# Two closing stages of a four-layer graph network: transposes one tile behind, finishing work behind the last scores

## The chip, the cores and the metric

The kernel runs on the 8 cores of one Trainium2 chip. Each core takes one of the 8 batch elements (1024 nodes with 128 features) and runs the same program; nothing passes between cores. The metric is the device time of one execution in microseconds (us), which the slowest core sets. A core has five engines that run their own instruction streams and meet at semaphores: PE (matrix products and transposes), DVE (vector), ACT (activation functions and copies), POOL (GpSimd) and SP (which issues the DMAs here).

## The reference

Four layers, each added to its input: a masked multi-head attention (L0) and three graph-attention layers. The change touches the last of them, L3, which holds two attentions: one without a mask, 256 wide ("fc" in the kernel), and one with the adjacency as its mask, 128 wide ("hand").

```python
def _gat(inp, adj_mask, W, a):
    h = jnp.matmul(inp, W)
    f1 = jnp.matmul(h, a[:F_, 0])
    f2 = jnp.matmul(h, a[F_:, 0])
    e = jax.nn.leaky_relu(f1[:, :, None] + f2[:, None, :], ALPHA)
    if adj_mask is not None:
        e = jnp.where(adj_mask[None, :, :] > 0, e, NEG_INF)
    att = jax.nn.softmax(e, axis=2)
    return jax.nn.elu(jnp.einsum('bij,bjf->bif', att, h))
# L3, with x already layer-normed and cut at 0
out = jax.nn.relu(jnp.matmul(x, mlp1_w) + mlp1_b)
residual = out
out = _gat(jax.nn.relu(out), None, W_fc, a_fc)
out = jax.nn.elu(out) + residual
out = jax.nn.relu(jnp.matmul(out, mlp2_w) + mlp2_b)
residual = out
out = _gat(jax.nn.relu(out), adj, W_hand, a_hand)
out = jax.nn.elu(out) + residual
return jax.nn.relu(out)
```

## The kernel before

The 1024 nodes are 8 tiles of 128 rows (t = 0 to 7), or 4 pairs of tiles (p = 0 to 3). Every engine's order is written out by hand: a class for each stage has one short method for each step and engine (`vector_g`, `scalar_exp2`, `tensor_gT`, ...), and a method for each engine (`vector`, `scalar`, `tensor`) that calls them in the order in which they are issued. An engine runs its instructions in that order and stands still at a wait until its semaphore is there.

**Unmasked stage (class `Fc`).** The weights of all 1024 x 1024 pairs are written by DVE in 16 instructions (L571, tile `clip_high`), in two halves of 512 columns, the first for tiles 0 to 3. Then, for tile t:

- PE sums over the nodes (`tensor_weigh`, L673, 8 products in 16 instructions).
- DVE divides (`vector_v`, L592 and L596); ACT takes exp (`scalar_exp1`, L634); DVE cuts it at 1 (`vector_cut`, L602); ACT takes exp again (`scalar_exp2`, L639); DVE makes g (`vector_g`, L608).
- PE transposes g (`tensor_gT`, L682) and DVE adds the residual to it (`vector_g2T`, L614).

For a pair p the second linear layer follows: PE `tensor_mlp2` (L692), ACT `scalar_o2T` (L643). From its result the hand stage's inputs are made in a block of three steps on PE: `hand.tensor_s2` (L233), `tensor_nat` (L699, a transpose back) and `hand.tensor_H` (L244). ACT copies them out in `hand.scalar_s2` (L254), `scalar_o2` (L648) and `hand.scalar_H` (L258). The products of `tensor_s2` and `tensor_H` share one PSUM bank for p = 0 to 2, so H waits until ACT has copied s2 out:

```python
if self.kind == "hand" and p < self.own:
    pe.wait_ge(self.s2_made, p + 1)
```

In the loop of `Fc.tensor`, step t issues weigh(t), gT(t-2), and then mlp2 of pair (t-4)/2 at even t, or the block of pair (t-5)/2 at odd t. ACT's step t has exp1(t), exp2(t-1), and o2T or the three copies of the same pairs. Four more steps drain the pipeline.

**Hand stage (class `Gat`, kind "hand").** It starts with `vector_max` of tile 0 (L273), which waits for the s2 of all four pairs. For tile t:

- DVE: `vector_max` (L273), `vector_shift` (L281), `vector_scores` (L289 and L293).
- ACT: `scalar_exp` (L352); PE transposes its result (`tensor_turned`, L403); ACT copies that out (`scalar_evacuate`, L359); PE weighs (`tensor_weigh`, L426); ACT takes exp and relu of the sum (`scalar_outs`, L368 and L369).
- The finishing work: DVE cuts (`vector_cut`, L326), ACT takes exp (`scalar_exp2`, L376), POOL adds the residual (`gpsimd_rest`, L446), DVE adds twice (`vector_finish`, L318 and L321), the second time into x. SP stores x in pairs of tiles.

DVE's loop issues the cut of tile t-3 and the finish of tile t-4 behind the scores of tile t; ACT's loop has evacuate(t-1), outs(t-2) and exp2(t-3) behind exp(t).

Of the kernel before, what the change touches and what calls it, by code (L numbers as in the profile page):

```python
# [16 lines left out]
ALU = mybir.AluOpType  # L17
ACT = mybir.ActivationFunctionType
# [5 lines left out]
NT = N // P  # L24
PAIRS = NT // 2
# [3 lines left out]
HALF = 512  # L29
HALF_TILES = HALF // P  # L30
# [134 lines left out]
class Gat:  # L165
# [158 lines left out]
    def vector_cut(self, dve, t):  # L324
        dve.wait_ge(self.out_made, t + 1)
        dve.tensor_scalar(self.m["ev"][:, t, :], self.m["ev"][:, t, :], 1.0, None, ALU.min).then_inc(self.cut_made, 1)  # L326

    def vector(self, dve, before, after):

        for t in range(NT + 6):  # L330
            if t < NT:
                self.vector_max(dve, t)
                self.vector_shift(dve, t)
                self.vector_scores(dve, t)
            if 1 <= t <= NT:
                self.vector_rden(dve, t - 1)
            if self.kind == "hand" and 0 <= t - 3 < NT:
                self.vector_cut(dve, t - 3)
            lag = 4 if self.kind == "hand" else 3
            before(t - lag)  # L340
            if 0 <= t - lag < NT:
                self.vector_finish(dve, t - lag)
            after(t - lag)
# [26 lines left out]

    def scalar_exp2(self, act, t):

        if self.kind == "hand":
            act.wait_ge(self.cut_made, t + 1)
            ev = self.m["ev"][:, t, :]
            act.activation(ev, ev, ACT.Exp, bias=self.w["minus1"][:]).then_inc(self.exp2_made, 1)  # L376

    def scalar(self, act, early, late):

        for t in range(NT + 7):  # L380
            if t < NT:
                self.scalar_exp(act, t)
            if 0 <= t - 1 < NT:
                self.scalar_evacuate(act, t - 1)
            if t < NT:
                early(t)
            if 0 <= t - 2 < NT:
                self.scalar_outs(act, t - 2)
            if t >= NT:
                early(t)  # L390
            if 0 <= t - 3 < NT:
                self.scalar_exp2(act, t - 3)
            late(t)


# [54 lines left out]
class Fc:  # L450
# [105 lines left out]
    def vector_factors(self, dve):  # L556
        dve.wait_ge(self.H_made, NT)
        dve.tensor_reduce(self.f2max[:], self.H[:, :, 0], AX_X, ALU.max).then_inc(self.f2max_made, 1)
        dve.wait_ge(self.G_made, 1)
        dve.tensor_scalar(self.mG[:, 0:1], self.G[:], -STEEP, None, ALU.mult).then_inc(self.mG_made, 1)  # L560
        dve.tensor_scalar(self.mG[:, 1:2], self.G[:], -SLOPE, None, ALU.mult).then_inc(self.mG_made, 1)
        for k in range(2):
            half = slice(k * HALF, (k + 1) * HALF)
            dve.wait_ge(self.F_made, k + 1)
            dve.tensor_scalar(self.F_row[:, half], self.F_row[:, half], 1.0, None, ALU.min).then_inc(self.F_cut, 1)
        dve.wait_ge(self.ED_made, 2)
        for k in range(2):
            dve.wait_ge(self.F_cut, k + 1)
            half = slice(k * HALF, (k + 1) * HALF)
            for j in range(NT):  # L570
                dve.tensor_scalar(self.prT[:, j, half], self.F_row[:, half], self.E[:, j:j + 1], self.D[:, j:j + 1],  # L571
                                  ALU.max, ALU.mult).then_inc(self.prT_made, 1)
# [44 lines left out]

    def vector(self, dve):
        self.vector_factors(dve)
        for t in range(NT + 3):  # L620
            if 0 <= t - 1 < NT:
                self.vector_cut(dve, t - 1)
            if 0 <= t - 3 < NT:
                self.vector_g2T(dve, t - 3)
            if 0 <= t - 2 < NT:
                self.vector_g(dve, t - 2)
            if t < NT:
                self.vector_v(dve, t)
# [21 lines left out]

    def scalar(self, act, hand):
        self.scalar_factors(act)
        for t in range(NT + 4):
            if t < NT:
                self.scalar_exp1(act, t)
            if 0 <= t - 1 < NT:
                self.scalar_exp2(act, t - 1)
            p = (t - 4) // 2
            if 0 <= p < PAIRS and t % 2 == 0:
                self.scalar_o2T(act, p)  # L660
            p = (t - 5) // 2
            if 0 <= p < PAIRS and t % 2 == 1:
                hand.scalar_s2(act, p)
                self.scalar_o2(act, p)
                hand.scalar_H(act, p)

    def tensor_weigh(self, pe, t):
        if t >= 4:
# [32 lines left out]

    def tensor(self, pe, hand):
        pe.wait_ge(self.w["ones_made"], 1)
        for t in range(NT + 4):
            if t < NT:
                self.tensor_weigh(pe, t)
            if 0 <= t - 2 < NT:
                self.tensor_gT(pe, t - 2)
            p = (t - 4) // 2
            if 0 <= p < PAIRS and t % 2 == 0:  # L710
# [650 lines left out]
def program(nc, x_in, adj_in, adjT_in, first_in, later_in, out):  # L1361
    with ExitStack() as ctx:
# [52 lines left out]
        hand = Gat(c, "hand", 2, "hand", x, x3, x4, None, gat_ps((7, 7), last=(1, 2)), w, nbias, shared, fc.o2T, fc.o2T_made)  # L1415
# [44 lines left out]
        @block.gpsimd  # L1460
        def _(pool):
            att.gpsimd(pool, norm1)

            pool.wait_ge(x1, NT)
            pool.memset(fc.H[:, :, W2 + 1:W2 + 2], 1.0).then_inc(w["ones_made"], 1)
            for t in range(NT):
                norm2.gpsimd_rstd(pool, w["minus_half"], t, t + 1)
            for t in range(NT):
                norm3.gpsimd_rstd(pool, w["minus_half"], t, t + 1)
            fc.gpsimd_G(pool)  # L1470
            for t in range(NT):
                hand.gpsimd_rest(pool, t, fc.o2m1, fc.o2_made, t // 2 + 1)

        @block.vector
        def _(dve):
# [33 lines left out]
        def _(act):  # L1509
# [160 lines left out]
```

## Time and profile before

| what | value |
|---|---|
| median of 3 runs | 271.97 us (271.83 to 272.43) |
| the profiled execution, its own time | 272.24 us |
| span of its slowest core (core 0) | 270.4 us; the other cores 267.7 to 269.0 us |
| busy on core 0 | PE 230.8 us (85%), DVE 196.6 (73%), ACT 159.4 (59%), POOL 40.3 (15%) |
| unmasked stage from its first weigh (190.01) to the end of the last (226.15), core 0 | 36.14 us: PE busy 35.11, DVE 16.98, ACT 7.05 |
| from there to the hand stage's first DVE instruction (234.97) | 8.82 us: PE 6.54, DVE 2.89, ACT 4.74 |
| from there to exp of the last tile (259.91) | 24.94 us: PE 20.84, DVE 24.50, ACT 18.50, POOL 3.35 |
| from there to the last write of x (268.19) | 8.28 us: PE 5.42, DVE 4.01, ACT 6.09, POOL 1.48 |

All figures are of one profiled execution, on its slowest core where none is named. An instruction is written with its line in the source (L273), its engine, and the tiles that it writes and reads. Busy shares are of the whole span; the two stages that the change touches are the last 80 us of it. The difference between an execution's own time and its span (1.84 us) lies around the span.

### The profile page before, as it was taken

What the parts mean: (1) busy time and instruction counts of PE and PEld (TensorE: products, weight loads), DVE (VectorE), ACT (ScalarE), POOL (GpSimd) and SP (SyncE); (2) the same over time, 40 slices, a digit from 0 to 9 for tenths busy, and PEclk for the clock granted to TensorE, in tenths of its full rate; (3) what the DMA queues carried; (4) which work ended last, traced back from release to release, by engine and by line L of the source; (5) the groups of instructions that cost most, each with busy time, mean ns of one, the idle gap of its engine ahead of it and who ended that gap; (6) DMA issues with size and microseconds to landing.
All of it is one profiled execution on the core that took longest, in us unless ns stands there. A gap on an engine that the chain in (4) does not pass through costs nothing.

```text
span 270.4 us, 4651 instructions; the slowest of 8 cores (267.7 to 270.4 us)
## 1 busy us (share of the span) xinstructions
PE 230.8 (85%) x1678; PEld 175.1 (65%) x1678; DVE 196.6 (73%) x496; ACT 159.4 (59%) x279; POOL 40.3 (15%) x69
## 2 busy tenths in 40 slices
PE   7889998899986977988959989996899988689883
PEld 7644223344533956878839978874788876479873
DVE  1798899989998878999559997301944324399963
ACT  2278796899647544976745866365012133459893
POOL 2500950000010230023210133100000000001211
PEclk9999999999999599999998999999599999999999
DMA  6896342134000000000000000000000000000001
GB/s 124 245 325 199 140 158 78 25 133 158 0 2 1 0 4 0 0 4 0 4 0 0 2 0 1 2 0 0 0 2 0 0 0 1 0 4 0 22 19 39
DMA packets 4758, 11.44 MB, mean 42 GB/s; under 512 B 384, under 2 KB 2432, under 8 KB 4608
## 3 DMA queue, kind: packets, MB, share of 16 engines
q1 hardware_dynamic: 4736, 11.16, 13.7%
q8 instruction: 13, 0.21, 0.3%
q14 instruction: 9, 0.07, 0.1%
HBM read 10.63 MB, written 0.52 MB: 41 GB/s over the span
## 4 chain that ended last, share of the span: by engine, by line
PE 41%; DVE 31%; issue 15%; ACT 10%; POOL 1%; DVEq 0%; POOLq 0%; ACTq 0%
PE psum L673 11%; DVE gat_y L273 9%; DVE att_wt L1132 4%; DVE gat_t L289 4%; ACT att_wt L1030 3%; PE psum L960 3%; PE psum L426 3%; PE psum L537 3%; PE psum L1000 2%; PE psum L983 2%; PE psum L927 2%; PE psum L988 2%; PE psum L520 1%; PE psum L403 1%; PE psum L233 1%
## 5 line engine op out<-in xcount | busy, mean ns | idle before, releaser
L1132 DVE SCALAR_TENSOR_TENSOR att_wt<-att_wt,clip_high 128x1024 f32<-128x1024 f32 x32 | 40.1, 1296 | 2.8 <-ACT att_wt L1030 2.6
L1030 ACT ACTIVATE att_wt<-psum,bounds 128x1024 f32<-128x1024 f32 x32 | 34.0, 1116 | 5.7 <-PE psum L960 5.6
L673 PE MATMUL psum<-fc_H,clip_high 128*128 128x257 f32 x128 | 31.7, 407 | 3.4 <-DVE clip_high L571 3.4
L403 PE MATMUL psum<-ident,gat_pr 128*128 128x128 f32 x192 | 25.8, 277 | 7.8 <-ACT gat_pr L352 7.8
L426 PE MATMUL psum<-gat_H,gat_prT 128*128 128x128 f32 x256 | 31.9, 278 | 0.1
L673 PEld LDWEIGHTS psum<-fc_H,clip_high 128*128 128x128 f32 x128 | 26.0, 206 | 7.9 <-issue 3.7
L136 POOL TENSOR_TENSOR ln_rstd<-ln_var_eps,minus_half 128x1 f32<-128x1 f32 (+2 forms) x21 | 18.6, 887 | 82.6 <-DVE ln_var_eps L123 82.5
L426 PEld LDWEIGHTS psum<-gat_H,gat_prT 128*128 128x128 f32 x256 | 29.9, 192 | 0.7 <-ACT gat_prT L359 0.2
L403 PEld LDWEIGHTS psum<-ident,gat_pr 128*128 128x128 f32 x192 | 20.9, 141 | 11.2 <-ACT gat_pr L352 11.1
L352 ACT ACTIVATE gat_pr<-gat_t,gat_shift 128x1024 f32<-128x1024 f32 x16 | 18.4, 1149 | 15.7 <-DVE gat_shift L293 8.5
L359 ACT ACTIVATE gat_prT<-psum 128x1024 f32<-128x1024 f32 x24 | 24.2, 1007 | 0.0
L273 DVE CUSTOM_DVE_ANT_0 gat_y<-gat_s2row,nbias 128x1024 f32<-128x1024 f32 x16 | 19.4, 1215 | 4.2 <-ACT gat_s2row L254 4.2
L634 ACT ACTIVATE fc_ev<-fc_v 128x256 f32<-128x256 f32 x8 | 3.3, 416 | 30.4 <-DVE fc_v L596 30.4
L289 DVE SCALAR_TENSOR_TENSOR gat_t<-gat_s2row,gat_H,gat_y 128x1024 f32<-128x1024 f32 x16 | 20.4, 1278 | 0.0
L960 PE MATMUL psum<-att_qT,att_kT 32*128 32x256 f32 (+1 forms) x192 | 18.3, 480 | 1.9 <-ACT att_wt L1030 1.9
L983 PE MATMUL psum<-att_wt,att_vn 128*32 128x256 f32 (+1 forms) x192 | 17.1, 458 | 1.3 <-DVE att_wt L1132 1.1
L988 PE MATMUL psum<-att_wt,att_hot 128*32 128x512 f32 x128 | 16.7, 593 | 0.0
L960 PEld LDWEIGHTS psum<-att_qT,att_kT 32*128 32x128 f32 x192 | 8.3, 183 | 12.1 <-ACT att_wt L1030 9.2
L446 POOL TENSOR_TENSOR gat_part<-gat_rv,fc_o_less 128x128 f32<-128x128 f32 x8 | 4.8, 604 | 75.4 <-ACT gat_rv L369 75.4
L426 PE MATMUL psum<-hand_H,gat_prT 128*128 128x128 f32 x128 | 15.8, 278 | 0.0
L426 PEld LDWEIGHTS psum<-hand_H,gat_prT 128*128 128x128 f32 x128 | 14.8, 192 | 0.3
L141 DVE TENSOR_SCALAR y<-x,ln_mean_var,ln_rstd 128x128 f32<-128x128 f32 x28 | 9.3, 378 | 6.1 <-POOL ln_rstd L136 6.0
(163 smaller groups left out, 413.2 us busy)
## 6 DMA issues: line engine op xcount, KB each, us to landing
adj<-in_adjT SPq DMA_DIRECT2D x8, 512.0 KB, 8.1
adj<-in_adj SPq DMA_DIRECT2D x8, 512.0 KB, 3.3
later<-in_later SPq DMA_DIRECT2D x1, 1420.0 KB, 14.5
x<-in_x SPq DMA_DIRECT2D x2, 256.0 KB, 3.4
out_x<-x SPq DMA_DIRECT2D x4, 128.0 KB, 1.8
first<-in_first SPq DMA_DIRECT2D x1, 257.0 KB, 5.2
```

The lines of the kernel that those rows point to most:

```text
L136: pool.tensor_tensor(self.rstd[:, t0:t1], self.var_eps[:, t0:t1], minus_half[:, t0:t1], ALU.pow).then_inc(self.rstd_made, t1 - t0)
L273: dve.tensor_tensor_reduce(self.m["y"][:, t % 2, :], self.s2row[:], self.nbias[:, t, :], 0.25, LOWEST, ALU.subtract, ALU.max, self.u[:, t: ...
L289: dve.scalar_tensor_tensor(out=self.m["t"][:, t % 2, :], in0=self.s2row[:], scalar=self.H[:, t, MINUS_S1:MINUS_S1 + 1], in1=self.m["y"][:, ...
L359: act.activation(self.m["prT"][:, t % 2, :], self.turned(t), ACT.Copy).then_inc(self.prT_made, 1)
L403: last = pe.transpose(self.turned(t)[:, j * P:(j + 1) * P], self.m["pr"][:, t % 3, j * P:(j + 1) * P], self.w["ident"])
L426: last = pe.matmul(self.acc(t), self.m["prT"][:, t % 2, j * P:(j + 1) * P], self.H[:, j, 0:F], start=(j == 0), stop=(j == NT - 1))
L673: last = pe.matmul(self.acc(t), self.prT[:, j, t * P:(t + 1) * P], self.H[:, j, 1:W2 + 2], start=(j == 0), stop=(j == NT - 1))
L960: last = pe.matmul(self.scores[:, h, s * width:(s + 1) * width], self.qkT["k"][own, c * P:(c + 1) * P], self.qkT["q"][own, start:start + w ...
L983: pe.matmul(ctx[h * D:(h + 1) * D, cols], self.vn[:, c, h * D:(h + 1) * D], self.wt[:, u % WT_RING, h, cols], start=True, stop=True, tile_ ...
L988: last = pe.matmul(self.sums[h * D:(h + 1) * D, :], self.hot[:, QC - 1 - i:QC - 1 - i + D], self.wt[:, u % WT_RING, h, :], start=(i == 0), ...
L1030: act.activation(self.wt[:, u % WT_RING, 2 * p:2 * p + 2, :], self.scores[:, 2 * p:2 * p + 2, :], ACT.Exp, bias=self.w["minus_clip"][:], s ...
L1132: dve.scalar_tensor_tensor(out=wt, in0=wt, scalar=LOWEST_WEIGHT, in1=high, op0=ALU.max, op1=ALU.min).then_inc(self.wt_made, 1)
```

## The change

In the unmasked stage every engine's loop runs over the 8 tiles alone, with what follows written out behind it:

- PE's step t issues weigh(t), then gT(t-1) in place of gT(t-2); mlp2 of pair (t-3)/2 at odd t from 3, the block of pair (t-4)/2 at even t from 4. Behind the loop stand gT(7), s2 of pair 2, mlp2 of pair 3, nat of pair 2, s2 of pair 3, and the rest.
- ACT's step t has exp1(t) and exp2(t) of the same tile, then o2T or the copies of the same pairs as PE.
- DVE writes the second half of the weights (8 of the 16 instructions) between the steps of tiles 0 and 1 in place of ahead of them. Its step t has v(t), g2T(t-1), cut(t), g(t).

In the hand stage DVE issues the scores of all 8 tiles with only `vector_rden` (L298) between them, then the cuts of tiles 0 to 4, and then the finishes, with the cuts of tiles 5 to 7 between them. ACT issues exp2 of tiles 0 to 2 behind outs(5), exp2 of 3 to 6 behind outs(6) and exp2(7) behind outs(7). POOL waits, ahead of its first add of that stage, until the scores of all 8 tiles are made.

```diff
+    def vector_hand(self, dve):
+        for t in range(NT):
+            self.vector_max(dve, t)
+            self.vector_shift(dve, t)
+            self.vector_scores(dve, t)
+            if t >= 1:
+                self.vector_rden(dve, t - 1)
+        for t in range(5):
+            self.vector_cut(dve, t)
+        self.vector_rden(dve, NT - 1)
+        for t in range(NT):
+            if t >= 5:
+                self.vector_cut(dve, t)
+            self.vector_finish(dve, t)
...
+    def scalar_hand(self, act):
+        for t in range(NT):
+            self.scalar_exp(act, t)
+            if t >= 1:
+                self.scalar_evacuate(act, t - 1)
+            if t >= 2:
+                self.scalar_outs(act, t - 2)
+        for t in range(3):
+            self.scalar_exp2(act, t)
+        self.scalar_evacuate(act, NT - 1)
+        self.scalar_outs(act, NT - 2)
+        for t in range(3, NT - 1):
+            self.scalar_exp2(act, t)
+        self.scalar_outs(act, NT - 1)
+        self.scalar_exp2(act, NT - 1)
...
+        for t in range(NT):
+            second = range(HALF_TILES * t, HALF_TILES * t + HALF_TILES) if t < 2 else ()
+            for j in second[0:1]:
+                self.vector_prT(dve, 1, j)
+            self.vector_v(dve, t)
+            for j in second[1:2]:
+                self.vector_prT(dve, 1, j)
+            if t >= 1:
+                self.vector_g2T(dve, t - 1)
+            self.vector_cut(dve, t)
+            for j in second[2:4]:
+                self.vector_prT(dve, 1, j)
+            self.vector_g(dve, t)
+        self.vector_g2T(dve, NT - 1)
...
     def scalar(self, act, hand):
         self.scalar_factors(act)
+        for t in range(NT):
+            self.scalar_exp1(act, t)
+            self.scalar_exp2(act, t)
+            p, late = divmod(t - 3, 2)
+            if p >= 0 and not late:
                 self.scalar_o2T(act, p)
+            elif p >= 0:
                 hand.scalar_s2(act, p)
                 self.scalar_o2(act, p)
                 hand.scalar_H(act, p)
...
+        for t in range(NT):
+            self.tensor_weigh(pe, t)
+            if t >= 1:
+                self.tensor_gT(pe, t - 1)
+            p, late = divmod(t - 3, 2)
+            if p >= 0 and not late:
                 self.tensor_mlp2(pe, p)
+            elif p >= 0:
                 hand.tensor_s2(pe, p)
                 self.tensor_nat(pe, p)
                 hand.tensor_H(pe, p)
+        self.tensor_gT(pe, NT - 1)
+        hand.tensor_s2(pe, 2)
+        self.tensor_mlp2(pe, 3)
+        self.tensor_nat(pe, 2)
+        hand.tensor_s2(pe, 3)
+        hand.tensor_H(pe, 2)
+        self.tensor_nat(pe, 3)
+        hand.tensor_H(pe, 3)
...
             for t in range(NT):
                 norm3.gpsimd_rstd(pool, w["minus_half"], t, t + 1)
             fc.gpsimd_G(pool)
+            pool.wait_ge(hand.t_made, NT)
             for t in range(NT):
                 hand.gpsimd_rest(pool, t, fc.o2m1, fc.o2_made, t // 2 + 1)
```

Three places show how the order moves. Line numbers of the changed kernel differ from those of the kernel before; the operation and its tiles identify a row.

PE, end of the unmasked stage, from the last tile's weigh on (before; L244 of pair 2, mlp2 of pair 3 and its block end it):

```order
L673 MATMUL psum<-fc_H,clip_high 128x257 x8
L682 MATMUL psum<-ident,fc_g 128x128 x2
L233 MATMUL psum<-fc_o2T,s_wide 128x256
L699 MATMUL psum<-ident,fc_o2T 128x128 x2
L244 MATMUL psum<-later,fc_o2T 128x131 x2
L682 MATMUL psum<-ident,fc_g 128x128 x2
L692 MATMUL psum<-fc_g2T,later 128x256 x2
L682 MATMUL psum<-ident,fc_g 128x128 x2
L233 MATMUL psum<-fc_o2T,s_wide 128x256
L699 MATMUL psum<-ident,fc_o2T 128x128 x2
L244 MATMUL psum<-later,fc_o2T 128x131 x2
L692 MATMUL psum<-fc_g2T,later 128x256 x2
```

The same place after the change, to the end of the stage:

```order
L711 MATMUL psum<-fc_H,clip_high 128x257 x8
L720 MATMUL psum<-ident,fc_g 128x128 x2
L730 MATMUL psum<-fc_g2T,later 128x256 x2
L720 MATMUL psum<-ident,fc_g 128x128 x2
L233 MATMUL psum<-fc_o2T,s_wide 128x256
L730 MATMUL psum<-fc_g2T,later 128x256 x2
L737 MATMUL psum<-ident,fc_o2T 128x128 x2
L233 MATMUL psum<-fc_o2T,s_wide 128x256
L244 MATMUL psum<-later,fc_o2T 128x131 x2
L737 MATMUL psum<-ident,fc_o2T 128x128 x2
L244 MATMUL psum<-later,fc_o2T 128x131 x2
```

One transpose of g and the block of pair 1 (s2, nat, H) now stand ahead of the last weigh, and the H of pair 2 stands behind the s2 of pair 3.

ACT, end of the hand stage, from exp of the last tile on, before:

```order
L352 ACTIVATE gat_pr,hand_den<-gat_t,hand_shift 128x1024
L359 ACTIVATE gat_prT<-psum 128x1024
L368 ACTIVATE gat_ev<-psum,hand_rden 128x128
L369 ACTIVATE gat_rv<-psum,hand_rden 128x128
L376 ACTIVATE gat_ev<-gat_ev,minus 128x128
L359 ACTIVATE gat_prT<-psum 128x1024
L368 ACTIVATE gat_ev<-psum,hand_rden 128x128
L369 ACTIVATE gat_rv<-psum,hand_rden 128x128
L376 ACTIVATE gat_ev<-gat_ev,minus 128x128
L368 ACTIVATE gat_ev<-psum,hand_rden 128x128
L369 ACTIVATE gat_rv<-psum,hand_rden 128x128
L376 ACTIVATE gat_ev<-gat_ev,minus 128x128 x2
```

And after the change:

```order
L366 ACTIVATE gat_pr,hand_den<-gat_t,hand_shift 128x1024
L373 ACTIVATE gat_prT<-psum 128x1024
L382 ACTIVATE gat_ev<-psum,hand_rden 128x128
L383 ACTIVATE gat_rv<-psum,hand_rden 128x128
L389 ACTIVATE gat_ev<-gat_ev,minus 128x128 x3
L373 ACTIVATE gat_prT<-psum 128x1024
L382 ACTIVATE gat_ev<-psum,hand_rden 128x128
L383 ACTIVATE gat_rv<-psum,hand_rden 128x128
L389 ACTIVATE gat_ev<-gat_ev,minus 128x128 x4
L382 ACTIVATE gat_ev<-psum,hand_rden 128x128
L383 ACTIVATE gat_rv<-psum,hand_rden 128x128
L389 ACTIVATE gat_ev<-gat_ev,minus 128x128
```

All eight of the second exps now stand behind exp of the last tile: three ahead of the last copy for PE, four between the outs of tiles 6 and 7.

DVE, hand stage, from the scores of the last tile on, before:

```order
L289 SCALAR_TENSOR_TENSOR gat_t<-hand_s2row,hand_H,gat_y 128x1024
L293 SCALAR_TENSOR_TENSOR hand_shift<-hand_masked_max,hand_below 128x1
L298 RECIPROCAL hand_rden<-hand_den 128x1
L326 TENSOR_SCALAR gat_ev<-gat_ev 128x128
L318 TENSOR_TENSOR gat_part<-gat_part,gat_ev 128x128
L321 SCALAR_TENSOR_TENSOR x<-gat_part,x 128x128
L298 RECIPROCAL hand_rden<-hand_den 128x1
L326 TENSOR_SCALAR gat_ev<-gat_ev 128x128
L318 TENSOR_TENSOR gat_part<-gat_part,gat_ev 128x128
L321 SCALAR_TENSOR_TENSOR x<-gat_part,x 128x128
```

And after the change:

```order
L289 SCALAR_TENSOR_TENSOR gat_t<-hand_s2row,hand_H,gat_y 128x1024
L293 SCALAR_TENSOR_TENSOR hand_shift<-hand_masked_max,hand_below 128x1
L298 RECIPROCAL hand_rden<-hand_den 128x1
L326 TENSOR_SCALAR gat_ev<-gat_ev 128x128 x5
L298 RECIPROCAL hand_rden<-hand_den 128x1
L318 TENSOR_TENSOR gat_part<-gat_part,gat_ev 128x128
L321 SCALAR_TENSOR_TENSOR x<-gat_part,x 128x128
```

The pair L318 and L321 then stands there for tiles 1 to 4, and L326, L318 and L321 follow for each of tiles 5, 6 and 7, so that the cut of tile 5 stands behind the finish of tile 4, and so on.

## Rows read from the trace of the kernel before

**Rows 1.** Timeline, ACT, hand stage: start us, us, engine, line, operation, [idle before <-releaser].

```profile
243.01 1.15 ACT L352 ACTIVATE gat_pr<-gat_t,hand_shift 128x1024 f32<-128x1024 f32 x1 [0.51 <-DVE hand_shift L293]
245.67 1.15 ACT L352 ACTIVATE gat_pr<-gat_t,hand_shift 128x1024 f32<-128x1024 f32 x1
...
259.91 1.15 ACT L352 ACTIVATE gat_pr<-gat_t,hand_shift 128x1024 f32<-128x1024 f32 x1 [0.63 <-DVE gat_t L289]
```

**Rows 2.** Source view of L293 (durations min/median/max in ns), and a late tile's timeline row.

```profile
L293 DVE SCALAR_TENSOR_TENSOR hand_shift<-hand_masked_max,hand_below x8: 151/280/416, 237.5 to 259.4; 128x1 f32<-128x1 f32 x8
...
252.24 0.41 DVE L293 SCALAR_TENSOR_TENSOR hand_shift<-hand_masked_max,hand_below 128x1 f32<-128x1 f32 x1
```

**Rows 3.** Timeline, POOL, hand stage: two of its eight adds.

```profile
251.90 0.74 POOL L446 TENSOR_TENSOR gat_part<-gat_rv,fc_o_less 128x128 f32<-128x128 f32 x1 [2.85 <-ACT gat_rv L369]
...
266.69 0.49 POOL L446 TENSOR_TENSOR gat_part<-gat_rv,fc_o_less 128x128 f32<-128x128 f32 x1 [1.29 <-ACT gat_rv L369]
```

**Rows 4.** Timeline, PE, unmasked stage: a block in the loop, and the drain.

```profile
215.31 0.38 PE L682 MATMUL psum<-ident,fc_g 128*128 128x128 f32 x2
...
217.92 3.63 PE L673 MATMUL psum<-fc_H,clip_high 128*128 128x257 f32 x16
...
228.10 0.69 PE L244 MATMUL psum<-later,fc_o2T 128*128 128x131 f32 x4 [1.11 <-ACT hand_s2row L254]
...
232.22 1.03 PE L692 MATMUL psum<-fc_g2T,later 128*128 128x256 f32 x4
```

**Rows 5.** Timeline, DVE, unmasked stage: steps of tile 7, and the hand stage's first.

```profile
226.15 0.17 DVE L592 RECIPROCAL fc_rden<-psum 128x1 f32<-128x1 f32 x1 [2.43 <-PE psum L673]
...
227.32 0.29 DVE L602 TENSOR_SCALAR fc_ev<-fc_ev 128x256 f32<-128x256 f32 x1 [0.48 <-ACT fc_ev L634]
...
229.64 0.43 DVE L608 SCALAR_TENSOR_TENSOR fc_g<-fc_v,fc_ev 128x256 f32<-128x256 f32 x1 [0.17 <-ACT fc_ev L639]
230.60 0.42 DVE L614 SCALAR_TENSOR_TENSOR fc_g2T<-psum,fc_o1T 128x256 f32<-128x256 f32 x1 [0.53 <-PE psum L682]
234.97 1.23 DVE L273 CUSTOM_DVE_ANT_0 gat_y<-hand_s2row,nbias 128x1024 f32<-128x1024 f32 x1 [3.94 <-ACT hand_s2row L254]
```

**Rows 6.** Timeline, ACT, unmasked stage, from the last weigh's end on.

```profile
227.20 0.49 ACT L639 ACTIVATE fc_ev<-fc_ev,minus 128x256 f32<-128x256 f32 x1
227.60 0.36 ACT L254 ACTIVATE hand_s2row<-psum 128x256 f32<-128x256 f32 x1
...
233.29 0.47 ACT L643 ACTIVATE fc_o2T<-psum,later 128x256 f32<-128x256 f32 x1 [0.47 <-PE psum L692]
```

**Rows 7.** Timeline, ACT, hand stage, behind exp of the last tile.

```profile
261.96 0.36 ACT L368 ACTIVATE gat_ev<-psum,hand_rden 128x128 f32<-128x128 f32 x1
...
262.46 0.41 ACT L376 ACTIVATE gat_ev<-gat_ev,minus 128x128 f32<-128x128 f32 x1
262.75 1.03 ACT L359 ACTIVATE gat_prT<-psum 128x1024 f32<-128x1024 f32 x1
```

**Rows 8.** Timeline, DVE, hand stage: the finishing work of tiles 6 and 7.

```profile
266.65 0.23 DVE L326 TENSOR_SCALAR gat_ev<-gat_ev 128x128 f32<-128x128 f32 x1 [0.77 <-ACT gat_rv L369]
...
267.37 0.29 DVE L321 SCALAR_TENSOR_TENSOR x<-gat_part,x 128x128 f32<-128x128 f32 x1
267.58 0.28 DVE L318 TENSOR_TENSOR gat_part<-gat_part,gat_ev 128x128 f32<-128x128 f32 x1
267.90 0.29 DVE L321 SCALAR_TENSOR_TENSOR x<-gat_part,x 128x128 f32<-128x128 f32 x1
```

**Rows 9.** Timeline, PE, hand stage: transposes of tiles 1 and 2.

```profile
241.65 1.09 PE L403 MATMUL psum<-ident,gat_pr 128*128 128x128 f32 x8 [0.63 <-ACT gat_pr L352]
...
244.45 1.04 PE L403 MATMUL psum<-ident,gat_pr 128*128 128x128 f32 x8
```

**Rows 10.** Windows, core 7: us, busy us (x instructions) of PE, PEld, DVE, ACT, POOL; PEclk, DMA share, GB/s.

```profile
230.60:234.00 3.40, 1.67 (x10) 1.23 (x10) 1.47 (x4) 1.53 (x4) 0.00 (x0) 1.00 0.00 0
234.00:237.40 3.40, 3.40 (x17) 3.40 (x17) 3.37 (x6) 1.24 (x2) 0.00 (x0) 0.50 0.02 5
```

More of the change, by code:

```diff
@@ L336, in vector @@
                 self.vector_rden(dve, t - 1)
[L337 to L343, printed above, removed]
+            before(t - 3)
+            if 0 <= t - 3 < NT:
+                self.vector_finish(dve, t - 3)
+            after(t - 3)
     def scalar_exp(self, act, t):
@@ L371, in scalar_exp2 @@
     def scalar_exp2(self, act, t):
[L373 to L376, printed above, removed]
+        act.wait_ge(self.cut_made, t + 1)
+        ev = self.m["ev"][:, t, :]
+        act.activation(ev, ev, ACT.Exp, bias=self.w["minus1"][:]).then_inc(self.exp2_made, 1)
+    def scalar_hand(self, act):
[13 more added lines that the diff above has]
+        self.scalar_exp2(act, NT - 1)
     def scalar(self, act, early, late):
@@ L390, in scalar @@
                 early(t)
-            if 0 <= t - 3 < NT:
-                self.scalar_exp2(act, t - 3)
             late(t)
@@ L566, in vector_factors, with vector_prT @@
         dve.wait_ge(self.ED_made, 2)
[L567 to L572, printed above, removed]
+        for j in range(NT):
+            self.vector_prT(dve, 0, j)
+    def vector_prT(self, dve, k, j):
+        half = slice(k * HALF, (k + 1) * HALF)
+        dve.wait_ge(self.F_cut, k + 1)
+        dve.tensor_scalar(self.prT[:, j, half], self.F_row[:, half], self.E[:, j:j + 1], self.D[:, j:j + 1],
+                          ALU.max, ALU.mult).then_inc(self.prT_made, 1)
     def gpsimd_G(self, pool):
@@ L619, in vector @@
         self.vector_factors(dve)
[L620 to L628, printed above, removed]
+        for t in range(NT):
[12 more added lines that the diff above has]
+        self.vector_g2T(dve, NT - 1)
     def scalar_exp1(self, act, t):
@@ L652, in scalar @@
         self.scalar_factors(act)
[L653 to L659, printed above, removed]
+        for t in range(NT):
[3 more added lines that the diff above has]
+            if p >= 0 and not late:
                 self.scalar_o2T(act, p)
-            p = (t - 5) // 2
-            if 0 <= p < PAIRS and t % 2 == 1:
+            elif p >= 0:
                 hand.scalar_s2(act, p)
@@ L665, in scalar @@
                 hand.scalar_H(act, p)
+        hand.scalar_s2(act, 2)
+        self.scalar_o2T(act, 3)
+        self.scalar_o2(act, 2)
+        hand.scalar_s2(act, 3)
+        hand.scalar_H(act, 2)
+        self.scalar_o2(act, 3)
+        hand.scalar_H(act, 3)
     def tensor_weigh(self, pe, t):
@@ L703, in tensor @@
         pe.wait_ge(self.w["ones_made"], 1)
[L704 to L710, printed above, removed]
+        for t in range(NT):
[4 more added lines that the diff above has]
+            if p >= 0 and not late:
                 self.tensor_mlp2(pe, p)
-            p = (t - 5) // 2
-            if 0 <= p < PAIRS and t % 2 == 1:
+            elif p >= 0:
                 hand.tensor_s2(pe, p)
@@ L1500, in _ @@
             fc.vector(dve)
-            hand.vector(dve, lambda i: None, lambda i: None)
+            hand.vector_hand(dve)
         def pair_at(t, lag):
@@ L1556, in _ @@
             fc.scalar(act, hand)
-            hand.scalar(act, lambda t: None, lambda t: None)
+            hand.scalar_hand(act)
         @block.tensor
```

## The prediction

> **What bounds the two stages now.** I read the timelines of PE, DVE and ACT in the last 80 us on the slowest core, then the windows of the other cores for the clock.
>
> In the hand stage, look first at the distance between one exp and the next. Early it is 2.66 us (243.01 to 245.67), and ACT went from one to the next without idling. From tile 3 to tile 7 the four steps take 14.24 us, 3.56 each, and ACT idles 0.63 us ahead of the last, waiting for DVE [rows 1]. What DVE does more in a late step is the cut, the two additions of the finish, and one thing that no listing shows: the 128x1 instruction L293 takes 0.15 us at best and 0.41 at 252.24, where it ends at 252.65, just as POOL's add ends (251.90 and 0.74 later) [rows 2, 3]. So POOL and DVE hold each other up once in each late tile, for 0.26 us.
>
> In the unmasked stage PE is the bound until its last weigh ends. The exception is the block of s2, nat and H. With the transpose ahead of it, it takes from 215.31 to the next weigh at 217.92, 2.61 us, of which over 1 us is idle: H of the other block waited 1.11 us for ACT's copy of s2 [rows 4]. Behind the last weigh stands a chain of small steps, from 226.15 to the hand stage's first instruction at 234.97, 8.82 us [rows 5].
>
> **Part A: transposes of the unmasked stage one tile behind.** Two effects with opposite signs.
>
> Ahead of the last weigh PE now has one more transpose of g and one more block, 2.61 us that stood in the drain [rows 4]. Both blocks also get longer. Before, s2's copy started 1.45 us after DVE took up the tile's sum (226.15 to 227.60): it stood behind the exp2 of the tile before, whose cut had long been made. Now it stands behind the exp2 of the same tile, and that waits for the cut. The cut starts at +1.17 and lasts 0.29, exp2 starts at about +1.49, and the copy stands 0.40 behind exp2 (227.20 to 227.60), at +1.89 [rows 5, 6]. That is 0.44 more idle time of PE in each block. H of pair 1 started 0.14 after the copy's end (227.60 + 0.36 to 228.10) [rows 4, 6]; I add 0.1 for that hand-off. The last weigh ends 2.61 + 0.88 + 0.1 = 3.6 us later.
>
> In return the drain has one tile's chain in it instead of three tiles' remains. From the last tile's sum: cut +1.17, exp2 +1.49 (0.49 long), g +2.01; g2T follows 0.96 behind g, at +2.97, and lasts 0.42; mlp2 of pair 3 at +3.43; o2T 1.07 behind mlp2 (232.22 to 233.29), at +4.50; the hand stage's first instruction 1.68 behind that (233.29 to 234.97), at +6.18 [rows 4, 5, 6]. 6.18 for 8.82 gives 2.64 back. What is late next in the drain is this same chain; s2 of pair 2 lies in the gap ahead of mlp2.
>
> Part A costs 3.6 - 2.64 = 0.96 us. Its bounds are 0.85 (no hand-off cost) and 1.3 (mlp2 and both H as slow to start as PE was after its other waits).
>
> **Part B: the hand stage.** Exp of tile 3 started 10.70 us after the stage's first instruction (234.97 to 245.67) [rows 1, 5]. No finishing work had come by then, so this stays. With the cuts, the finishes and POOL's adds gone from the loop, the four later steps take 2.66 each: 10.70 + 10.64 = 21.34 in place of 24.94 (234.97 to 259.91). That is 3.60 saved. A step of 2.70 would save 3.4.
>
> The work comes back in the drain, which was 8.28 us, from exp at 259.91 to the last write of x at 267.90 + 0.29 [rows 1, 8]. Take the start of the last exp as 0. ACT's queue: copy at 1.15, outs(5) at 2.05 (261.96), three exp2 from 2.55 on, 0.29 apart (262.46 to 262.75), so the last copy at 3.42, 0.58 later than before; 0.90 for it, 0.50 for outs(6), exp2(3) at 4.82 and exp2(4) at 5.11, each lasting 0.41 [rows 7]. The five early cuts on DVE are long done. The finish is two instructions, the second 0.32 behind the first (267.58 to 267.90), the next 0.21 behind that (267.37 to 267.58) [rows 8]: finish(3) at 5.26, finish(4) at 5.79, cut(5) at 6.32. Here DVE and ACT start to alternate, and this is the part to see: cut(5) stands behind finish(4), exp2(5) waits for cut(5), cut(6) stands behind finish(5), and outs(7) stands behind exp2(6) on ACT. So cut(5) lasts 0.23, exp2(5) starts at 6.58, finish(5) at 7.02, cut(6) at 7.55, exp2(6) at 7.81, outs(7) at 8.10. PE had the last tile's sum ready nearly 2 us earlier. Then cut(7) at 8.78 (behind finish(6)), exp2(7) at 9.04, finish(7) at 9.48, its end at 10.09. The drain grows by 1.81 us; 1.75 and 1.95 are its bounds, by whether POOL's adds touch finish(3).
>
> Part B saves 3.60 - 1.81 = 1.79 us.
>
> **Edits that I cost at nothing.** The second half of the weights' 16 instructions moves between tiles 0 and 1 on DVE; PE needs it at tile 4, several weighs later. A transpose one tile behind finds its g ready: g is made 2.01 after the sum, some 0.4 later where two of the moved instructions stand between, and the weigh that covers it takes about 3.5 (its 16 instructions show as 3.63) [rows 4, 5]. POOL's new wait has nothing queued behind it but the eight adds. Five can start at once when the last scores are made, 0.49 each [rows 3], and DVE asks for the first some 3 us later, since exp2(0) starts only at 2.55; that slack is the cover. The stores of x come later, but only the last pair's lies at the end, as before.
>
> **Sum.** 0.96 - 1.79 = -0.83, about -0.8. The profiled execution took 272.24, of which 270.4 is span; it stands 0.27 above the median of 271.97. So 271.4 for that execution and **271.2** for the median. With all bounds in one direction the change is -1.0 or -0.15: 270.9 to 271.8 is the likeliest case's own range.
>
> **Rival 1: the last cut meets POOL's last add.** Cut(7) becomes free at 8.78, and POOL's add of tile 7 is released at about 8.8 by the same outs. If the add is first, DVE waits on the path to the end. L293 lost 0.26 that way [rows 2], which makes 271.5. For it: they are a few hundredths apart. Against it: in the trace before, the cut of the last tile was 0.04 ahead of the add (266.65 and 266.69) and took its usual 0.23 [rows 3, 8]. Chance 0.18. The Trainium skill (SBUF — State Buffer, "SBUF: two separate sides") says of the port pair that DVE and GpSimd share that whoever starts first "gets the pair for the whole instruction; the other fully blocks". By that an add of 0.49 would cost the whole 0.49, and the sum would be 271.7; the trace's late L293 lost only what was left of the add when DVE got there.
>
> **Rival 2: PE becomes the loop's bound.** Where PE waited for exp, its step from one tile's transposes to the next was 2.80 us (241.65 to 244.45) [rows 9], 0.14 over DVE's. If the four later steps go at that pace, 0.56 is lost: 271.8. Against it: without a wait ahead PE kept up with exp in the steps to 245.67 [rows 1, 9]. Chance 0.10.
>
> **Rival 3: slower, by the clock.** PE now stands still some 1.5 us in each of two blocks, and again between the last weigh and the last g. On core 7 the granted clock was 0.50 (the 1.2 GHz level) from 234.0 to 237.4, after PE had been busy 1.67 of the 3.40 us before [rows 10]. I estimate a weigh there at twice its time, since the level is half. If one block's pause brings such a stretch of 3.4 us on a slow core, 1.7 us of weighing is lost: 272.9. It decides as soon as one core falls, since the slowest core counts. Against it: that core's pause was longer than a block's, and around it PE had only small products, whereas a block lies between two full weighs. Chance 0.12. The Trainium skill (TensorE: Matmul & The Clock Gate, Part 1) says that the low level is the default and that activity releases it. By that a longer pause between weighs speaks for this rival; the trace agrees so far that the fall came behind a stretch that was half idle, and no row shows one behind a block.
>
> **Rival 4: the order does not do what it says.** If g came 0.5 us late for the seven transposes inside the loop, PE would lose 3.5 us there: 274.7. The slack above leaves little room for it. Chance 0.05.
>
> **Chances and range.** The forecast has 0.55. About 0.2% of this kernel's time, 0.54 us, is what a measurement can tell from no change, and the forecast of -0.8 stands just beyond it. Within its own range four parts in five lie beyond, which makes 0.44 of "faster" and 0.11 of "same". Rival 1 splits 0.07 and 0.11, rival 2 is mostly "same", rivals 3 and 4 are slower. Together 0.53 faster, 0.31 same, 0.16 slower. The range runs from 270.7, a little under the forecast's lower bound for the spread of the runs, to 272.4, above rivals 1 and 2; rivals 3 and 4, 0.17, stay outside.
>
> **What would show it.** Right: in the changed profile the last exp starts about 21.3 us after the hand stage's first instruction; the last write of x ends about 10.1 after that exp, with ACT idle ahead of exp2(5), exp2(6) and exp2(7), waiting for DVE's cut; PE's H waits about 1.5 us for s2's copy in both blocks; from the last sum of the unmasked stage to the hand stage's first instruction it is 6.2. Wrong: steps of 2.8 us with PE busy throughout (rival 2), a last cut of 0.4 us or more (rival 1), a granted clock under 1.00 behind a block (rival 3), or PE idle ahead of its transposes of g (rival 4).

## The result and the profile after

The changed kernel takes 270.87 us (median of 7 runs, 269.75 to 271.64) against 271.97 (7 runs) of the kernel before: 1.10 us less, ratio 0.9956 with a 95% interval of 0.9934 to 0.9977. Its profiled execution took 271.64, against 272.24. Executions in which the cores of one die ran over 1% longer at a lower granted clock (8 of the 33 of the kernel before in one of the later timings, at some 277) are left out of all medians and ratios here.

Lengths of the stages, in us. They are the same on all eight cores within 0.03, apart from the first, which depends on the clock. There it is given for cores whose granted clock was 1.00 throughout, for cores with one stretch of 3.4 us at the low level (0.50) in it, and for cores with a stretch of 6.8 us, of which 5.8 fall into the stage (before, core 0: 0.50 up to 195.80).

| from, to | before | after |
|---|---|---|
| first weigh to the last tile's sum | 33.38 / 34.97 / 36.14 | 36.99 / 38.58 / 39.76 |
| to the hand stage's first instruction | 8.81 | 6.32 |
| to exp of the last tile | 24.95 | 21.36 |
| to the last write of x | 8.28 | 10.17 |

At an equal clock that is 3.61 - 2.49 - 3.59 + 1.89 = **-0.58 us**. Core 3, the slowest after the change, has the low clock where core 0 had it before (near 86, 141 and 189 us), so these two compare directly: last write of x at 267.61 and 268.19, also -0.58. The further 0.5 of the medians lies in none of these stages at an equal clock.

Windows of the changed kernel, its four stages on core 3 (columns as in [rows 10]):

```profile
190.00:229.76 39.76, 36.68 (x166) 31.09 (x167) 18.03 (x50) 9.25 (x22) 0.00 (x0) 0.93 0.00 1
229.76:236.08 6.32, 4.42 (x24) 3.12 (x23) 2.13 (x6) 2.89 (x7) 0.00 (x0) 1.00 0.00 0
236.08:257.44 21.36, 19.46 (x170) 18.53 (x169) 21.08 (x48) 17.75 (x34) 0.07 (x1) 1.00 0.01 2
257.44:267.61 10.17, 6.30 (x55) 5.92 (x53) 6.78 (x25) 7.25 (x18) 3.51 (x8) 0.99 0.13 39
```

In the third window DVE is busy 21.08 of 21.36: it is the bound as before, with less to do, and POOL's adds have left. In the first the clock, 0.93, hides what the change did. Core 0 shows it at the full clock:

```profile
188.94:225.94 37.00, 33.91 (x166) 28.60 (x167) 18.02 (x50) 9.27 (x22) 0.00 (x0) 1.00 0.00 1
```

PE idles 37.00 - 33.91 = 3.09 there. The timeline of PE on core 3 has all of it (1.50 + 1.59) ahead of two rows, the H of the two blocks, which answer to L244 in [rows 4]. The last three rows are the drain:

```profile
214.36 0.71 PE L244 MATMUL psum<-later,fc_o2T 128*128 128x131 f32 x4 [1.50 <-ACT hand_s2row L254]
...
225.56 0.69 PE L244 MATMUL psum<-later,fc_o2T 128*128 128x131 f32 x4 [1.59 <-ACT hand_s2row L254]
...
232.28 0.44 PE L720 MATMUL psum<-ident,fc_g 128*128 128x128 f32 x2 [1.48 <-DVE fc_g L637]
232.56 0.60 PE L233 MATMUL psum<-fc_o2T,s_wide 128*128 128x256 f32 x2
233.24 1.13 PE L730 MATMUL psum<-fc_g2T,later 128*128 128x256 f32 x4
```

ACT's timeline says why. The copy (L254) stands behind exp2 (L673), and exp2 waits 0.36 for the cut of the same tile:

```profile
223.86 0.42 ACT L668 ACTIVATE fc_ev<-fc_v 128x256 f32<-128x256 f32 x1 [2.91 <-DVE fc_v L625]
224.64 0.51 ACT L673 ACTIVATE fc_ev<-fc_ev,minus 128x256 f32<-128x256 f32 x1 [0.36 <-DVE fc_ev L631]
225.06 0.36 ACT L254 ACTIVATE hand_s2row<-psum 128x256 f32<-128x256 f32 x1
```

In the hand stage (ACT, core 3) exp keeps a step of 2.66 to the end, without idle time ahead of it (before: [rows 1]). The drain then has three waits for DVE's cut, and outs of tile 7 (L382) come only at 265.64, between two of them:

```profile
254.78 1.15 ACT L366 ACTIVATE gat_pr<-gat_t,hand_shift 128x1024 f32<-128x1024 f32 x1
...
257.44 1.15 ACT L366 ACTIVATE gat_pr<-gat_t,hand_shift 128x1024 f32<-128x1024 f32 x1
...
262.27 0.71 ACT L389 ACTIVATE gat_ev<-gat_ev,minus 128x128 f32<-128x128 f32 x2
264.10 0.40 ACT L389 ACTIVATE gat_ev<-gat_ev,minus 128x128 f32<-128x128 f32 x1 [1.13 <-DVE gat_ev L326]
265.33 0.40 ACT L389 ACTIVATE gat_ev<-gat_ev,minus 128x128 f32<-128x128 f32 x1 [0.82 <-DVE gat_ev L326]
265.64 0.35 ACT L382 ACTIVATE gat_ev<-psum,hand_rden 128x128 f32<-128x128 f32 x1
265.88 0.35 ACT L383 ACTIVATE gat_rv<-psum,hand_rden 128x128 f32<-128x128 f32 x1
266.55 0.40 ACT L389 ACTIVATE gat_ev<-gat_ev,minus 128x128 f32<-128x128 f32 x1 [0.31 <-DVE gat_ev L326]
```

PE's last weigh, whose sum those outs take, had run from 261.93 to 263.98. DVE in the same stretch (before: [rows 8]):

```profile
262.72 0.36 DVE L318 TENSOR_TENSOR gat_part<-gat_part,gat_ev 128x128 f32<-128x128 f32 x1 [0.56 <-ACT gat_ev L389]
...
263.85 0.22 DVE L326 TENSOR_SCALAR gat_ev<-gat_ev 128x128 f32<-128x128 f32 x1
264.54 0.29 DVE L318 TENSOR_TENSOR gat_part<-gat_part,gat_ev 128x128 f32<-128x128 f32 x1 [0.47 <-ACT gat_ev L389]
264.86 0.29 DVE L321 SCALAR_TENSOR_TENSOR x<-gat_part,x 128x128 f32<-128x128 f32 x1
265.07 0.22 DVE L326 TENSOR_SCALAR gat_ev<-gat_ev 128x128 f32<-128x128 f32 x1
...
266.30 0.22 DVE L326 TENSOR_SCALAR gat_ev<-gat_ev 128x128 f32<-128x128 f32 x1
...
267.31 0.29 DVE L321 SCALAR_TENSOR_TENSOR x<-gat_part,x 128x128 f32<-128x128 f32 x1
```

Read the two listings as one: cut 263.85, exp2 264.10, finish 264.54, cut 265.07, exp2 265.33, outs 265.64. While one engine works the other waits, although neither PE nor the data asks for it.

### The profile page after: what moved, and what is told of

Read it like the earlier page. It is cut to its first block, busy times and chain, and to the rows that moved or that the text cites. A ratio compares the mean times of both kernels' runs of the same rounds, so it can differ in the third digit from the quotient of the medians.

```text
span 269.9 us, 4651 instructions; the slowest of 8 cores (266.0 to 269.9 us)
## 1 busy us (share of the span) xinstructions
PE 229.8 (85%) x1678; PEld 174.9 (65%) x1678; DVE 196.1 (73%) x496; ACT 160.2 (59%) x279; POOL 39.0 (14%) x69
## 4 chain that ended last, share of the span: by engine, by line
PE 38%; DVE 31%; issue 16%; ACT 12%; POOL 1%; DVEq 0%; POOLq 0%; ACTq 0%
PE psum L711 11%; DVE gat_y L273 9%; DVE att_wt L1176 4%; ACT att_wt L1074 3%; DVE gat_t L289 3%; PE psum L1004 3%; PE psum L564 3%; PE psum L1044 2%; PE psum L1027 2%; PE psum L971 2%; PE psum L1032 2%; PE psum L547 1%; PE psum L915 1%; PE psum L953 1%; PE psum L730 1%
## 5 line engine op out<-in xcount | busy, mean ns | idle before, releaser
L289 DVE SCALAR_TENSOR_TENSOR gat_t<-gat_s2row,gat_H,gat_y 128x1024 f32<-128x1024 f32 x16 | 20.4, 1278 | 0.0
L473 POOL TENSOR_TENSOR gat_part<-gat_rv,fc_o_less 128x128 f32<-128x128 f32 x8 | 3.6, 462 | 76.3 <-DVE gat_t L289 70.4
L621 DVE RECIPROCAL fc_rden<-psum 128x1 f32<-128x1 f32 x8 | 1.4, 169 | 17.8 <-PE psum L711 17.8
```

Source lines behind the costliest of these rows:

```text
L289: dve.scalar_tensor_tensor(out=self.m["t"][:, t % 2, :], in0=self.s2row[:], scalar=self.H[:, t, MINUS_S1:MINUS_S1 + 1], in1=self.m["y"][:, ...
```

## The experiments

Each kernel was timed beside the kernel before, the first four of the table in one session, where the kernel before had a median of 271.56 us, and the last four in another, on another chip, where it had 271.70. "By the ratio" below means the recorded ratio times that median; it can differ by some tenths of a us from the difference of the two medians. Stage lengths are those of the table above, the first on a core whose granted clock was 1.00 throughout that stage.

| kernel | median us | ratio to before (95%) | weighs | to hand | scores | hand drain |
|---|---|---|---|---|---|---|
| part A alone | 273.25 | 1.0049 (1.0025 to 1.0073) | 36.99 | 6.32 | 24.95 | 8.28 |
| part B alone | 270.02 | 0.9950 (0.9927 to 0.9973) | 33.38 | 8.81 | 21.36 | 10.17 |
| change without POOL's wait | 271.43 | 0.9997 (0.9978 to 1.0015) | 36.99 | 6.32 | 21.88 | 10.17 |
| the change again | 271.15 | 0.9986 (0.9968 to 1.0004) | 36.99 | 6.32 | 21.36 | 10.17 |
| copy first | 270.00 | 0.9917 (0.9890 to 0.9945) | 35.26 | 6.32 | 21.36 | 10.17 |
| cuts early | 269.94 | 0.9938 (0.9914 to 0.9961) | 36.99 | 6.32 | 21.36 | 9.12 |
| both | 268.19 | 0.9868 (0.9839 to 0.9897) | 35.26 | 6.32 | 21.36 | 9.12 |
| both, two more moves | 266.97 | 0.9825 (0.9797 to 0.9854) | 35.26 | 6.32 | 21.36 | 8.53 |

The time of an execution is that of its slowest core, and which core that is depends much on the clock. The span averaged over all eight cores and all executions varies less. Against the kernel before of the same session it differs by +1.18, -1.60, -0.08 and -0.52 us in the first four rows, and by -2.03, -1.75, -3.36 and -4.33 in the last four (95% intervals, estimated from the scatter of the executions, of 0.2 to 0.3 us to either side in the first four and 0.3 to 0.5 in the last four). The stages give +1.12, -1.70, -0.06, -0.58, -2.31, -1.63, -3.36 and -3.95.

**Part A alone** (the unmasked stage of the change, the hand stage of before):

```diff
-            hand.vector_hand(dve)
+            hand.vector(dve, lambda i: None, lambda i: None)
-            hand.scalar_hand(act)
+            hand.scalar(act, lambda t: None, lambda t: None)
-            pool.wait_ge(hand.t_made, NT)
```

> The unmasked stage's new order with the hand stage as before. Theory (the prediction): part A costs time by itself. From the first weigh to the hand stage's first instruction 1.1 us more than before, since both pauses of PE ahead of H are longer (about 1.5 us each) by more than the drain gives back (6.3 in place of 8.8); the hand stage takes 33.2 us as before. 273.1 us, slower than before by 1.1. Rival: part A is where the gain comes from, the shorter drain outweighs the loop: 270.9 to 271.4.

By its stages 3.61 - 2.49 = 1.12 us slower; 1.3 by the ratio, with an interval (0.7 to 2.0 us) that holds the 1.12. The unmasked half of the change costs time.

**Part B alone** (the reverse, with POOL's wait):

```diff
-        for t in range(NT):
-            self.tensor_weigh(pe, t)
-            if t >= 1:
-                self.tensor_gT(pe, t - 1)
...
+        for t in range(NT + 4):
+            if t < NT:
+                self.tensor_weigh(pe, t)
+            if 0 <= t - 2 < NT:
+                self.tensor_gT(pe, t - 2)
```

> The hand stage's new order with the unmasked stage as before. Theory: the whole gain is here. Last exp 21.35 us after the stage's first instruction (24.94 before), last write of x 10.2 after that exp (8.28 before): 1.7 us saved, 270.3 us. Rival: the two parts need each other (the hand stage profits from the inputs' new order), and alone it saves under 0.8: 271.2 or more.

By its stages 3.59 - 1.89 = 1.70 us faster, 1.4 by the ratio (interval 0.7 to 2.0). The two parts meet nowhere: each stage has the length in the whole change that it has in its part.

**Without POOL's wait**:

```diff
-            pool.wait_ge(hand.t_made, NT)
```

> The changed kernel without POOL's wait, so that its adds run beside the scores again. Theory: POOL and DVE hold each other up, 0.26 us for each of the adds that fall into the loop (four of them ahead of the last exp), and the loop is bound by DVE: steps of 2.9 in place of 2.66 from tile 4 on, last exp 22.4 us after the stage's first instruction, 1.0 us slower than the changed kernel. Rival: ACT and PE have as little slack as DVE, but DVE has some (the hold-up falls into a wait), so nothing changes: within 0.3 us of the changed kernel.

The scores take 0.52 us more, half of what was expected. In the medians it is 0.28 more than the change again, which by itself would fit the rival (within 0.3); the stage shows that the hold-up is there. DVE and POOL, core 3:

```profile
246.67 1.20 DVE L273 CUSTOM_DVE_ANT_0 gat_y<-hand_s2row,nbias 128x1024 f32<-128x1024 f32 x1
...
249.47 1.20 DVE L273 CUSTOM_DVE_ANT_0 gat_y<-hand_s2row,nbias 128x1024 f32<-128x1024 f32 x1
250.60 0.08 DVE L273 DVE_READ_ACCUMULATOR2_ANT hand_masked_max<- 128x1 f32 x1
250.72 0.29 DVE L281 SCALAR_TENSOR_TENSOR hand_below<-hand_masked_max,hand_H 128x1 f32<-128x1 f32 x1
```

```profile
249.51 1.47 POOL L473 TENSOR_TENSOR gat_part<-gat_rv,fc_o_less 128x128 f32<-128x128 f32 x1 [1.32 <-ACT gat_rv L383]
```

The step is 2.80 in place of 2.66. The hold-up has moved from L293, where it was 0.26 [rows 2], to L281, which took 0.29 in place of 0.16 and ended as the add ended. So the wait is worth 0.13 a tile, in four tiles, and no more; the expectation had carried over the price of another meeting.

**The change again**, unaltered, to see whether -0.58 or -1.1 is its size:

> The changed kernel unchanged, beside the others and in more rounds. Theory: cores with the same granted clock differ by 0.6 us from the kernel before (1.1 lost in the unmasked stage, 1.7 gained in the hand stage), and the rest of the 1.1 us that was measured is which cores were at the low clock level in those runs: 0.5 to 0.8 us faster than before. Rival: the order itself makes low clock levels rarer, and 1.1 us comes out again.

-0.38 us by the ratio (interval -0.9 to +0.1). With the first measurement (-1.8 to -0.6) it stands on both sides of the -0.58 of the stages; the first excludes no change, the second excludes 1 us. The span averaged over all cores (267.72 against 268.24) says -0.52, with an interval of -0.7 to -0.3: the sum of the stages holds, and the 1.1 of the rival did not come again. What the first measurement had beyond the stages is not settled. In the profiled executions the first stage alone varies by 1.6 or 2.8 us with the low clock near 189 us, which comes on different cores in each kernel here; that it made the difference was not shown.

**Copy first**: in the loop of `Fc.scalar`, s2's copy ahead of exp2 of the same tile.

```diff
             self.scalar_exp1(act, t)
+            p, late = divmod(t - 3, 2)
+            if p >= 0 and late:
+                hand.scalar_s2(act, p)
             self.scalar_exp2(act, t)
...
             elif p >= 0:
-                hand.scalar_s2(act, p)
                 self.scalar_o2(act, p)
```

> One edit to the changed kernel: in the two blocks of the unmasked stage ACT copies s2 out between exp1 and exp2 of the same tile, in place of behind exp2. Theory (part A costs 1.1 us because H in each block waits 1.5 us for a copy that stands behind exp2, which stands behind DVE's cut): the copy starts when exp1 ends, about 0.79 us sooner (213.15 in place of 213.94), H waits about 0.7 us, first weigh to last sum falls by 1.6 us (to 35.4 on a core without a low clock there), the rest of the stages stays, and the kernel is 1.6 us faster than the changed kernel: about 1.3 us of gain from part A in place of its cost, near 269.4 us. Rival (the pause is not set by the copy's place: exp2 being later makes g late for the transpose, or PE waits for something else): the stage keeps 37.0, or PE idles ahead of its transposes of g, and the time stays within 0.5 us of the changed kernel.

The theory holds: 1.73 us came out of the weighs (1.6 expected), and no other stage moved. The median, 270.00, is above the 269.4 expected; against the kernel before it is 1.7 faster in the medians and 2.3 by the ratio, and the stages say 2.31 (0.58 + 1.73). The H rows of PE and the copy on ACT (core 7):

```profile
213.46 0.71 PE L244 MATMUL psum<-later,fc_o2T 128*128 128x131 f32 x4 [0.63 <-ACT hand_s2row L254]
...
223.80 0.69 PE L244 MATMUL psum<-later,fc_o2T 128*128 128x131 f32 x4 [0.72 <-ACT hand_s2row L254]
```

```profile
222.97 0.42 ACT L668 ACTIVATE fc_ev<-fc_v 128x256 f32<-128x256 f32 x1 [2.91 <-DVE fc_v L625]
223.29 0.37 ACT L254 ACTIVATE hand_s2row<-psum 128x256 f32<-128x256 f32 x1
223.75 0.51 ACT L673 ACTIVATE fc_ev<-fc_ev,minus 128x256 f32<-128x256 f32 x1
```

The copy fits into the gap in which ACT waited for the cut: exp2 starts 0.78 behind exp1, as it did without the copy between them (223.86 to 224.64 above), so g is no later. With it part A gains: 35.26 + 6.32 = 41.58 against 42.19 before, 0.61 less.

**Cuts early**:

```diff
-            if t >= 5:
-                self.vector_cut(dve, t)
+            if t == 0:
+                self.vector_cut(dve, 5)
+            if t == 3:
+                self.vector_cut(dve, 6)
+            if t == 7:
+                self.vector_cut(dve, 7)
             self.vector_finish(dve, t)
```

> One edit to the changed kernel: DVE issues the cuts of tiles 5, 6 and 7 ahead of finish(0), finish(3) and finish(7) in place of ahead of finish(5), (6) and (7). Theory (the drain of the hand stage is long because DVE and ACT take turns over the last three tiles, so that outs(7) comes nearly 2 us after PE's sum is ready): ACT issues exp2(3) to exp2(6) without idling, outs(7) comes about 1.1 us sooner, last exp to last write of x falls from 10.17 to about 9.05, nothing else moves, and the kernel is 1.1 us faster than the changed one, near 270.0 us. Rival (the drain is bound by something else, POOL's adds or the finishes): the drain stays over 9.8 us and the time within 0.4 us of the changed kernel.

10.17 became 9.12. ACT's rows on core 6, where the last exp started at 256.71:

```profile
261.54 1.28 ACT L393 ACTIVATE gat_ev<-gat_ev,minus 128x128 f32<-128x128 f32 x4
263.30 0.37 ACT L386 ACTIVATE gat_ev<-psum,hand_rden 128x128 f32<-128x128 f32 x1 [0.47 <-PE psum L457]
```

The four exps run without a pause, and outs of tile 7 wait for PE's sum, 6.59 behind the last exp in place of 8.20. So the alternation is what had made outs(7) late and the drain long. Less came off the drain (1.05) than off outs(7) (1.61), since DVE now has the finishes of tiles 5 and 6 ahead of the last cut (ACT waits 0.85 for it).

**Both**:

> The edits of copy_first and cuts_early together. Theory (two waits that have nothing to do with each other): the savings add, 1.6 + 1.1 = 2.7 us below the changed kernel, near 268.3 us; first weigh to last sum 35.4, drain of the hand stage 9.05. Rival (one saving is given back, by the clock or by a wait in the stage between): under 2.0 us.

1.73 + 1.05 = 2.78 below the change in the stages, as the sum says. By the ratio it is 3.6 below the kernel before, where the stages give 0.58 + 2.78 = 3.4.

**Both, with two more moves**:

```diff
-            if t == 7:
+            if t == 6:
                 self.vector_cut(dve, 7)
...
-        for t in range(3):
+        for t in range(2):
             self.scalar_exp2(act, t)
         self.scalar_evacuate(act, NT - 1)
+        self.scalar_exp2(act, 2)
```

> Both, with two more moves in the drain of the hand stage: ACT copies out the last tile's transposes (evacuate 7) ahead of exp2(2) in place of behind it, and DVE cuts tile 7 ahead of finish(6) in place of finish(7). Theory (what is left of the drain is the chain evacuate, PE's weigh, outs, cut, exp2, finish of the last tile, and whatever stands ahead of its steps in ACT's queue costs its own time): last exp to last write of x about 8.5 us, 0.5 less than in both, near 267.8 us. Rival (PE's weigh of the last tile or the finishes on DVE have become the bound): the drain is as in both, 9.0, and so is the time.

The drain is 8.53. The kernel is 4.8 us faster than before (ratio 0.9825, 0.9797 to 0.9854), where the stages give 0.58 + 1.73 + 1.64 = 3.95, just outside the interval (4.0 to 5.5 us); the span averaged over all cores gives 4.33, also a little more. The rest stays open, as above. ACT's drain on core 2 has lost its long waits:

```profile
258.92 1.29 ACT L393 ACTIVATE gat_ev<-gat_ev,minus 128x128 f32<-128x128 f32 x4
260.38 0.37 ACT L386 ACTIVATE gat_ev<-psum,hand_rden 128x128 f32<-128x128 f32 x1 [0.18 <-PE psum L458]
260.65 0.36 ACT L387 ACTIVATE gat_rv<-psum,hand_rden 128x128 f32<-128x128 f32 x1
261.34 0.40 ACT L393 ACTIVATE gat_ev<-gat_ev,minus 128x128 f32<-128x128 f32 x1 [0.33 <-DVE gat_ev L326]
```

Outs of tile 7 wait for PE's weigh alone. What is late next shows on DVE and POOL:

```profile
261.08 0.22 DVE L326 TENSOR_SCALAR gat_ev<-gat_ev 128x128 f32<-128x128 f32 x1
261.22 0.54 DVE L318 TENSOR_TENSOR gat_part<-gat_part,gat_ev 128x128 f32<-128x128 f32 x1
```

```profile
261.09 0.53 POOL L478 TENSOR_TENSOR gat_part<-gat_rv,fc_o_less 128x128 f32<-128x128 f32 x1 [1.46 <-ACT gat_rv L387]
```

L318 of tile 6 took 0.54 in place of 0.29 beside POOL's last add: the price of rival 1, on another instruction.

## Why the prediction was right, step by step

The forecast was 271.2 with a sum of -0.83. The median came out at 270.87, the stages at -0.58, and the profiled execution at 271.64 where 271.4 was worked out. Each mechanism was there; the terms miss by 0.25 together, and -0.58 lies within the prediction's own bounds (-1.0 to -0.15):

| term | predicted | measured |
|---|---|---|
| last weigh ends later | 3.6 | 3.61 |
| drain of the unmasked stage | 6.18 | 6.32 |
| hand stage, first instruction to last exp | 21.34 | 21.36 |
| last exp to last write of x | 10.09 | 10.17 |
| part A | +0.96 (0.85 to 1.3) | +1.12 |
| part B | -1.79 | -1.70 |

- **The blocks.** The pause of each was put down to s2's copy behind exp2 of the same tile. The waits of 1.50 and 1.59 are there, and copy first, which moves nothing else, took 1.73 back.
- **The drain of the unmasked stage** is the mis-sized term, by 0.14. Behind the last sum, g started at +2.04 (predicted 2.01), g2T at +3.00 (2.97), mlp2 at +3.48 (3.43), o2T at +4.64 (4.50). Most of it is mlp2, whose row lasts 1.13 there, for 1.03 in [rows 4].
- **The scores.** The steps of 2.66 held. The prediction counted POOL's adds as gone from the loop and the wait that sends them away as free. Both were so: without the wait 0.52 of the 3.59 is lost. In the new order that is 0.13 a tile, where L293 had lost 0.26 in the old one.
- **The hand drain.** Cut(5) came at 6.41 behind the last exp (6.32), outs(7) at 8.20 (8.10), the last cut at 8.86 (8.78). The 0.08 starts at finish(3), whose first instruction took 0.36, beside POOL's add of tile 6 (262.47, 0.46 long); that was the bound named in the prediction.
- **Rival 1** did not come. The last cut started at 266.30, POOL's add at 266.32, and the cut took its 0.22. The prediction could not resolve such a margin (8.78 against about 8.8), so it gave a chance; the margin was 0.02 on all eight cores.
- **Rival 2** did not come: PE's transposes follow exp at 2.66.
- **Rival 3** did not come. In the profiled execution of the changed kernel the granted clock was 1.00 on all eight cores from 196 to 236 us, with both blocks in between. The low level did come once more, in the hand stage's drain (the 0.99 of the fourth window above; 0.93 on core 0), but only after PE's last weigh had ended: the drain is 10.17 on every core.
- **Rival 4** did not come. The transposes of g in the loop have no idle time ahead of them.

The 0.5 by which the median fell below the stage sum is in none of these steps; in the second timing the gain by the ratio fell 0.2 short of that sum. That the first timing came out at a clear gain, and on the far side of the forecast, owes to this 0.5, and no mechanism of the prediction earned it: it was luck as far as these runs show.

## What to carry to other kernels

When a step moves up by one tile, look at what now stands ahead of it in each engine's queue and waits for the same tile: here one copy behind one exp turned a gain of 0.6 us into a cost of 1.1. Where two engines hand work to each other over the last tiles, issue the producer's step as soon as its input allows, ahead of older items that nobody waits for; that was worth 1.05 us for three instructions. And split a change that moves little into its parts before judging it: this one was +1.1 and -1.7.

## What the runs showed of the hardware that was not expected

What a POOL add costs DVE depends on the instruction that it meets. L293 lost 0.26 [rows 2], L281 0.13, L318 0.25, and L321 0.30 (in cuts early on core 6, 0.59 in place of 0.29 at 264.01, beside the add of 264.00). An add that starts just behind gat_y (0.04 later) lasts 1.47 in place of some 0.46, to 0.3 behind gat_y's end, so POOL pays there and DVE little. Before the change it was the same 0.31: L289 (251.05, 1.28 long) ended at 252.33, and the add that began beside it at 252.64 [rows 3]. The Trainium skill (SBUF — State Buffer, "SBUF: two separate sides") says that whoever starts first holds the shared ports for the whole instruction. The 1.47 agrees with it for POOL; for DVE the rows agree if it comes to wait only for what is left of the add.

Five cuts issued in a row meet POOL's adds as well. In the changed kernel, where POOL is released with them, they took 1.85 (L326 x5, from 257.34), and without POOL's wait, where one add ran beside them, 1.00. Here that is hidden, since ACT asks for the first at 259.98.
